# B and C projected for two chunks at a time and copied to SBUF by ScalarE; carry columns copied by GpSimd

## The edit

TensorE issues the B and C projections of two chunks together, after xi of every even chunk. ScalarE copies each of them to SBUF in float32 (four buffers each for B and C), between its copies of xi and z, and VectorE reads them there. The banks of B and C, for the next projections and for the output blocks, now wait for these copies (`bce_done`). The carry columns are copied by GpSimd.

```diff
+    bs = [at(f"bs{i}", T, F32, p_bc[i]) for i in range(4)]
+    cs = [at(f"cs{i}", T, F32, p_cc[i]) for i in range(4)]
...
 # gpsimd
+                for c in range(MC * (NS - 1)):
+                    e.wait_ge(h_done, c + 1)
+                    if c >= MC:
+                        e.wait_ge(hc_done, c - MC + 1)
+                    e.tensor_copy(hcar[:, c % MC:c % MC + 1], hb[c % 3][:, T - 1:T]).then_inc(hc_done, 1)
...
 # tensor
-                            if j == 0:
+                            if j == 0 and mc % 2 == 0:
+
                                 if mc >= 2:
-                                    e.wait_ge(bx_done, MC * s + mc - 1)
-                                    e.wait_ge(t_done, MC * s + mc - 1)
+                                    e.wait_ge(bce_done, 2 * (MC * s + mc))
                                 elif s:
-                                    e.wait_ge(sg_done, 4 * s - 1 + mc)
+                                    e.wait_ge(sg_done, 4 * s)
                                 else:
-                                    e.wait_ge(sl_done, 8 * NS - 2 + 2 * mc)
-                                e.matmul(bank(BB[mc % 2]), WBC[0:64, mc * 128:(mc + 1) * 128],
-                                         bcr[s % 2][0:64, :], start=True, stop=True)
-                                e.matmul(bank(CB[mc % 2]), WBC[64:128, mc * 128:(mc + 1) * 128],
-                                         bcr[s % 2][64:128, :], start=True, stop=True).then_inc(bc_mm, 1)
+                                    e.wait_ge(sl_done, 8 * NS)
+                                for m in (mc, mc + 1):
+                                    e.matmul(bank(BB[m % 2]), WBC[0:64, m * 128:(m + 1) * 128],
+                                             bcr[s % 2][0:64, :], start=True, stop=True)
+                                    e.matmul(bank(CB[m % 2]), WBC[64:128, m * 128:(m + 1) * 128],
+                                             bcr[s % 2][64:128, :], start=True, stop=True).then_inc(bc_mm, 1)
...
-                            e.wait_ge(bx_done, MC * s + 15 + p)
-                            e.wait_ge(t_done, MC * s + 15 + p)
+                            e.wait_ge(bce_done, 2 * MC * (s + 1))
...
 # scalar
-                def carry(c):
-
-                    e.wait_ge(h_done, c + 1)
-                    if c >= MC:
-                        e.wait_ge(hc_done, c - MC + 1)
-                    e.activation(hcar[:, c % MC:c % MC + 1], hb[c % 3][:, T - 1:T], AF.Copy).then_inc(hc_done, 1)
+                def bc_out(c):
+
+                    m = c % MC
+                    e.wait_ge(bc_mm, c + 1)
+                    if c >= 4:
+                        e.wait_ge(t_done, c - 3)
+                    elif c == 3:
+                        e.wait_ge(g_out[2], 16 * 2 * NS)
+                        e.wait_ge(g_out[3], 16 * 2 * NS)
+                    e.activation(bs[c % 4][:], bank(BB[m % 2]), AF.Copy).then_inc(bce_done, 1)
+                    e.activation(cs[c % 4][:], bank(CB[m % 2]), AF.Copy).then_inc(bce_done, 1)
...
                         e.activation(xi[c % 3][:], bank(XZ[q % 3]), AF.Copy).then_inc(xz_done, 1)
+                        if mc % 2 == 0:
+                            bc_out(c)
                         e.wait_ge(xz_mm, q + 2)
                         if c >= 3:
                             e.wait_ge(y_done, c - 2)
                         e.activation(sz[c % 3][:], bank(XZ[(q + 1) % 3]), AF.Silu).then_inc(xz_done, 1)
-                        if s + 1 < NS:
-                            if mc:
-                                carry(c - 1)
-                            if mc == WPRO_AT:
-                                bc_raw(s + 1)
+                        if mc % 2 == 0:
+                            bc_out(c + 1)
+                        if s + 1 < NS and mc == WPRO_AT:
+                            bc_raw(s + 1)
...
 # vector
-                    mc = c % MC
-                    e.wait_ge(bc_mm, c + 1)
+                    e.wait_ge(bce_done, 2 * c + 1)
                     e.wait_ge(xz_done, 2 * c + 1)
                     if c >= 2:
                         e.wait_ge(h_done, c - 1)
-                    e.tensor_tensor(bx[c % 2][:], bank(BB[mc % 2]), xi[c % 3][:], op=ALU.mult).then_inc(bx_done, 1)
+                    e.tensor_tensor(bx[c % 2][:], bs[c % 4][:], xi[c % 3][:], op=ALU.mult).then_inc(bx_done, 1)
...
+                        e.wait_ge(bce_done, 2 * c + 2)
                         if c >= 2:
                             e.wait_ge(u_done, c - 1)
-                        e.tensor_tensor(tb_[c % 2][:], bank(CB[mc % 2]), hb[c % 3][:], op=ALU.mult).then_inc(t_done, 1)
+                        e.tensor_tensor(tb_[c % 2][:], cs[c % 4][:], hb[c % 3][:], op=ALU.mult).then_inc(t_done, 1)
```

More of the change, by code:

```diff
@@ L130, in build_program @@
     gt = [at(f"gt{i}", DM, F32) for i in range(2)]
+    p_lr = top[0]
     lr = at("lr", T, BF16)
@@ L158, in build_program @@
     arep = [at("arep0", T, F32), arep1]
+    p_bc = [p_lr, p_lr + 4096, p_x + 2048, p_gt + 4096]
+    p_cc = [p_lr + 2048, p_x, top[0], p_gt + 6144]
+    bs = [at(f"bs{i}", T, F32, p_bc[i]) for i in range(4)]
+    cs = [at(f"cs{i}", T, F32, p_cc[i]) for i in range(4)]
+    top[0] += 2048
     assert max(top[0], p_end) <= nc.sbuf_usable_end, (top[0], p_end, nc.sbuf_usable_end)
@@ L201, in build_program @@
         fm_done, xz_done, bcr_done = sem("fm_done"), sem("xz_done"), sem("bcr_done")
+        bce_done = sem("bce_done")
         na_done, ex_done, ln_done, a_done = sem("na_done"), sem("ex_done"), sem("ln_done"), sem("a_done")
@@ L717, in _ @@
                         e.activation(sz[c % 3][:], bank(XZ[(q + 1) % 3]), AF.Silu).then_inc(xz_done, 1)
-                        if s + 1 < NS:
-                            if mc:
-                                carry(c - 1)
-                            if mc == WPRO_AT:
-                                bc_raw(s + 1)
+                        if mc % 2 == 0:
+                            bc_out(c + 1)
+                        if s + 1 < NS and mc == WPRO_AT:
+                            bc_raw(s + 1)
                     if s + 1 < NS:
-                        carry(MC * s + MC - 1)
                         decay(s + 1)
```

## The program it belongs to

```python
# x: 8 x 4096 x 1024; one of the 8 on each core
xn = layernorm(x)
# recurrent part
xi, z = split(xn @ W_in)                      # 2048 channels each
proj = xi @ W_xp                              # 1 + 64 + 64 columns
a = exp(-exp(A_log) * softplus(proj[0]))      # one decay for each token
B, C = proj[1:65] @ W_B, proj[65:129] @ W_C   # 64 -> 2048 channels
h[t] = a[t] * h[t-1] + (B * xi)[t]            # scan over the sequence
s = ((C * h + D * xi) * silu(z)) @ W_out
# mixture with low-rank experts, top 2 of 4
g = silu(sum_e w_e * relu(xn @ Wi.T + lora_e) @ Wo.T)
return x + s * g
```

## The kernel as it stood

| | |
|---|---|
| time, median of 3 runs | 1771.23 us |
| profiled execution: time, span of its slowest core | 1771.94 us, 1770.4 us |
| TensorE matmuls busy | 1732.3 us (98%) |
| VectorE busy, whole span | 971.8 us (55%) |
| ScalarE busy, whole span | 451.5 us (26%) |
| GpSimd busy, whole span | 47.3 us (3%) |
| chain that ended last | PE 97%, DMA 2%, DVE 1% |
| mean granted TensorE clock of a core | 0.995 to 0.997 |
| copy of 128x512 float32 out of PSUM on ScalarE (L713, L628) | 597 ns |
| 128x1024 product on VectorE, one operand in PSUM (L862); sum, both in SBUF (L868) | 1225 ns; 1226 ns |
| VectorE: product with B (L848), with C (L949), scan (L940) | 691, 684, 1278 ns |

### Its profile

The page is one execution under the profiler, slowest core; times in us unless marked ns, Lnnn a source line. Parts: engine busy times, 40 slices in busy tenths (PEclk is TensorE's granted clock), DMA queues, the critical chain, the costliest instruction groups (busy, mean ns, idle before and its releaser), DMA issues.

```text
span 1770.4 us, 25993 instructions; the slowest of 8 cores (1765.7 to 1770.4 us)
## 1 busy us (share of the span) xinstructions
PE 1732.3 (98%) x9152; PEld 762.6 (43%) x9152; DVE 971.8 (55%) x1259; ACT 451.5 (26%) x703; POOL 47.3 (3%) x88
## 2 busy tenths in 40 slices
PE   3999999999999999999999999999999999999998
PEld 1344444444444444444444544444444444444443
DVE  3631732714506317327135077777868695959595
ACT  1222222222222222222222122232313131313130
POOL 5000000000000000000002100000000000000000
PEclk9999999999999999999999999999999999999999
DMA  9992021021021020210258771203040404040302
GB/s 176 181 176 78 24 72 36 13 84 36 13 78 31 19 78 25 74 34 13 72 114 160 125 149 71 97 32 136 1 167 1 167 1 167 1 154 14 119 25 96
DMA packets 46239, 137.63 MB, mean 78 GB/s; under 512 B 5536, under 2 KB 5664, under 8 KB 43040
## 3 DMA queue, kind: packets, MB, share of 16 engines
q1 hardware_dynamic: 30816, 100.79, 16.2%
q0 software_dynamic: 15296, 35.18, 12.4%
HBM read 129.18 MB, written 41.94 MB: 97 GB/s over the span
## 4 chain that ended last, share of the span: by engine, by line
PE 97%; DMA 2%; DVE 1%; issue 0%; POOL 0%; ACT 0%; SPq 0%; DVEq 0%; ACTq 0%; POOLq 0%
PE ps L545 26%; PE ps L512 25%; PE ps L469 25%; PE ps L578 12%; PE ps L391 2%; PE ps L556 2%; DMA Bst<-b_stk 1%; PE ps L417 1%; PE ps L355 1%; DMA gt<-x 0%; PE ps L405 0%; PE ps L434 0%; PE ps L426 0%; PE ps L380 0%; PE ps L369 0%; PE ps L382 0%
## 5 line engine op out<-in xcount | busy, mean ns | idle before, releaser
L545 PE MATMUL ps<-xnT,W_in 128*128 128x512 bf16 x2048 | 467.8, 380 | 0.0
L469 PE MATMUL ps<-xnT,WiT 128*128 128x512 bf16 x2048 | 466.4, 381 | 1.2 <-DVE vv L904 0.8
L512 PE MATMUL ps<-WoT,hw 128*128 128x512 bf16 x2048 | 450.0, 379 | 0.0
L512 PEld LDWEIGHTS ps<-WoT,hw 128*128 128x128 bf16 x2048 | 197.6, 98 | 234.2 <-issue 3.6
L469 PEld LDWEIGHTS ps<-xnT,WiT 128*128 128x128 bf16 x2048 | 191.9, 98 | 244.1 <-issue 31.2
L545 PEld LDWEIGHTS ps<-xnT,W_in 128*128 128x128 bf16 x2048 | 189.3, 98 | 238.8 <-issue 29.0
L898 DVE TENSOR_TENSOR hw<-u,w1r 128x2048 bf16<-128x2048 bf16 x64 | 78.4, 1225 | 318.2 <-ACT u L674 318.2
L578 PE MATMUL ps<-W_out,ych 128*128 128x512 bf16 x1024 | 223.5, 379 | 0.0
L674 ACT ACTIVATE u<-ps 128x2048 bf16<-128x2048 f32 x64 | 120.1, 1877 | 262.9 <-PE ps L391 262.9
L904 DVE SCALAR_TENSOR_TENSOR vv<-ps,w2r 128x2048 bf16<-128x2048 f32 x64 | 146.6, 2290 | 18.2 <-PE ps L391 17.9
L578 PEld LDWEIGHTS ps<-W_out,ych 128*128 128x128 bf16 x1024 | 100.2, 98 | 119.2
(11 more groups left out here) (87 smaller groups left out, 662.6 us busy)
## 6 DMA issues: line engine op xcount, KB each, us to landing
xnT<-xnT SPq DMA_DIRECT2D x16, 1024.0 KB, 6.0
g_scr<-gt SPq DMA_DIRECT2D x64, 256.0 KB, 2.0
gld<-g_scr SPq DMA_DIRECT2D x32, 512.0 KB, 3.8
xl<-x SPq DMA_DIRECT2D x32, 512.0 KB, 4.7
out<-xl SPq DMA_DIRECT2D x32, 512.0 KB, 2.9
xld<-x SPq DMA_DIRECT2D x30, 512.0 KB, 5.8
WiT<-wi_t POOLq DMA_DIRECT2D x32, 256.0 KB, 32.5
WoT<-wo_t POOLq DMA_DIRECT2D x8, 1024.0 KB, 78.2
```

The source lines that it names most:

```text
L469: i = e.matmul(P[g % 2][:, j * 512:(j + 1) * 512], WiT[:, c:c + 128], x[:, kc * T:(kc + 1) * T], start=(kc == 0), stop=(kc == KC - 1))
L512: i = e.matmul(bank(u), hw[:, fc * T + p * 128:fc * T + (p + 1) * 128], WoT[:, h * 16384 + fc * 512:h * 16384 + (fc + 1) * 512], start=(fc ...
L545: i = e.matmul(bank(XZ[q % 3]), W_in[:, c:c + 128], x[:, kc * T:(kc + 1) * T], start=(kc == 0), stop=(kc == KC - 1))
```

## Expected

TensorE was taken to bound the changed part; 64 visits saved at 0.21 us give 13.5 us, less one microsecond for VectorE's thin margin: 1771.2 - 12.5 = 1758.7 us, range 1756 to 1767.

## Measured

New time over old: 0.9925, so faster.

| | before | after |
|---|---|---|
| time of the undisturbed runs | 1771.43 us, median of 4 (1771.22 to 1771.84) | 1757.99 and 1758.47 us |
| ratio to before, 95% interval | | 0.9925 (0.9903 to 0.9946) |
| profiled execution: time, span of its slowest core | 1771.94, 1770.4 us | 1758.47, 1756.9 us |
| TensorE matmuls busy | 1732.3 us | 1719.3 us |
| VectorE busy | 971.8 us | 966.8 us |

What follows compares the result with a forecast made beforehand.

Steps and rivals of the forecast that it cites:

- The cost of a visit, read as 0.21 us beyond one matmul step: TensorE, projection stage: a B/C pair costs 0.43 us, one 0.216 step plus about 0.21 entering and leaving the 64-row shape.
- The second pair of a visit as one plain step: TensorE, B/C projections: the second pair costs one plain step, so each of 64 visits saved gives 0.21 us, 13.5 us.
- The prediction's other case: TensorE: second pair's weights load in the open, 0.1 us or so a pair; half the gain, near 1764.5 us.
- VectorE just fits: VectorE, per chunk: 3.73 us of work under the new period of 3.77; operands from SBUF take about the same as PSUM.
- one microsecond off the gain: Forecast total: one microsecond subtracted from the 13.5 us gain for VectorE's thin margin, giving 1771.2 - 12.5 = 1758.7 us.
- Two waits that move but cost nothing: Product with B 0.6 us later on even chunks, absorbed by three buffers; stage-start product with g ends 1396.79, before TensorE's 1397.04.
- The copies bring no time themselves: ScalarE: two copies of about 0.60 us a chunk, 2.4 us with xi and sz in 3.77, narrowly off the path.
- GpSimd's carries as a danger to VectorE: VectorE: disturbed by GpSimd's carry copies and made later by ScalarE's copies, it needs 0.2 us more a chunk.
- The prediction's strongest way to slower: VectorE needs 3.93 us a chunk and sets the pace; 6.4 us on top, 1777.6 us; chance of slower 0.08.

## Review

### Why the prediction was right

Predicted was 1758.7 us, a range of 1756 to 1767 and a chance of 0.84 for faster; measured 1758.2, ratio 0.9925 (0.9903 to 0.9946). The main cause is what was forecast: TensorE, the bound, changes to the 64-row shape and back 64 times instead of 128, and each round trip saved gives 0.21 us, 13.4 us in all by the trace, 13.2 by the device time.

- **The cost of a visit, read as 0.21 us beyond one matmul step.** Right. In the kernel after, two chunks take 7.55 us, before 7.76. With B and C projected one chunk at a time, and all else as after, the time was that of the kernel before (ratio 1.0001), so the gain comes with the grouping, and not with the copies or the carries by themselves. With full-row matmuls in place of the 64-row ones the cost vanished: every matmul stood 0.216 us behind the last, and one or two chunks at a time took the same (ratios 1.0002 and 1.0005). The cost is thus that of going to the 64-row matmuls and back, and not of the waits, the banks or the position in the stream. The first part of the kernel before shows as much for 32 rows: 16 full-row matmuls and one step of four 32-row ones take 3.89 us, where 17 plain steps would take 3.67. The Trainium skill, page "TensorEngine Tiling (Array Packing)", section "Key Properties", says that a change of tiling mode drains TensorE, while going from tile to tile doesn't; the trace agrees, with 0.21 us for a change and its return and nothing for the second pair.
- **The second pair of a visit as one plain step.** Right: it starts 0.22 us after the first. The prediction's other case, in which the second pair's weights load while TensorE stands and half the gain is lost (1764.5 us), didn't come.
- **VectorE just fits.** Right: 3.69 us of work a chunk, where 3.73 was counted, in a period of 3.77. Its products took 688 and 683 ns with B and C in SBUF, 691 and 684 with them in PSUM. The prediction summed 13.5 us (64 x 0.21 is 13.4) and took one microsecond off the gain for this thin margin, a size for which it had no row. No run shows that microsecond: the trace gives 13.4, but the interval of the ratio is nearly 4 us to either side and can't tell 12.5 from 13.5. That the forecast lies within 0.5 us of the measured time is in part luck.
- **Two waits that move but cost nothing.** Right, both: B times xi now starts 1.33 us after ScalarE begins with xi of an even chunk, before 0.77, so 0.56 later where 0.6 was forecast, and no wait of TensorE on VectorE or ScalarE shows at the projections. At a stage's start the last product with g ends 0.25 us before TensorE gets to the pair.
- **The copies bring no time themselves.** They were counted as off the path, and that holds: alone with GpSimd's carries they moved nothing (1.0001). But the gain can't be had without them. Grouping with VectorE still reading PSUM took 1822.7 us beside 1771.7 for the kernel before, ratio 1.0287, since TensorE waited 49 times, 60 us in all, for the product with C of the chunk before. The prediction didn't price that; it said only what the copies cost and not what they make possible.
- **GpSimd's carries as a danger to VectorE.** The prediction's strongest way to slower was 3.93 us of VectorE's work a chunk, in part through these copies. It didn't come: the work was 3.69 us, and with the carries back on ScalarE the ratio was the same, 0.9925.

No run tells what part of the 0.21 us is draining and what part the load of the first weights in the new shape, nor whether a 64-row matmul without a partner on the other half would pay the same; the change needs only the sum for a pair.

### What to carry to other kernels

Where TensorE is busy all the time, take the distance of plain matmuls times their count from the period, and look at what is left: here 0.21 us around each visit to a partial-row shape. The busy share doesn't show it (98% before and after), because the busy time of a matmul, 0.38 us, is longer than a step. Group matmuls of one shape. With one pair of 64-row matmuls to a visit, the visit takes as long as two full-row matmuls (ratio 1.0002 with full rows), so the small shape wins nothing there. Before grouping, ask who frees the banks: an engine with time to spare, which reads them out early, can turn a loss of 51 us into a gain of 13.

### What was not expected of the hardware

The carry copy, one column of 128 float32, took 195 ns on ScalarE and 828 ns in the mean on GpSimd (183 to 1642). In the timeline of the kernel after it ends when VectorE's instructions with two SBUF operands end (L874 ych, L968 tb):

```profile
1321.72 0.67 DVE L874 TENSOR_TENSOR ych<-ub,sz 128x512 bf16<-128x512 f32 x1
...
1322.00 1.04 POOL L358 COPY hcar<-hb 128x1 f32<-128x1 f32 x1 [3.21 <-DVE hb L958]
...
1322.31 0.68 DVE L968 TENSOR_TENSOR tb<-cs,hb 128x512 f32<-128x512 f32 x1
...
1325.63 0.66 DVE L874 TENSOR_TENSOR ych<-ub,sz 128x512 bf16<-128x512 f32 x1
...
1325.91 0.43 POOL L358 COPY hcar<-hb 128x1 f32<-128x1 f32 x1 [2.87 <-DVE hb L958]
```

It ends at 1323.04, 0.05 us after tb, and at 1326.34, 0.05 us after ych. VectorE isn't slowed: ych took 666 ns in the median before and 665 after, tb 684 and 683. With the grouping kept but VectorE reading B and C in PSUM again, so that its products with B and C have only one SBUF operand each, the copy never took longer than 498 ns. There it ends after ych, while tb runs:

```profile
1329.80 0.67 DVE L872 TENSOR_TENSOR ych<-ub,sz 128x512 bf16<-128x512 f32 x1
...
1330.07 0.44 POOL L358 COPY hcar<-hb 128x1 f32<-128x1 f32 x1 [3.44 <-DVE hb L956]
...
1330.38 0.68 DVE L965 TENSOR_TENSOR tb<-ps,hb 128x512 f32<-128x512 f32 x1
```

So most of the 828 ns is waiting behind VectorE, as far as these times show; the shortest copy on GpSimd, 183 ns, is no longer than ScalarE's. No run was made for this alone. The Trainium skill, page "SBUF — State Buffer", section "Who interferes with whom", says that a VectorE instruction with two SBUF inputs and a GpSimd instruction that reads SBUF exclude one another; the traces fit, with 1642 ns at most where tb reads two SBUF operands and 498 where it reads one. The carry has time until its buffer of h is written again, three chunks later, so the 0.8 us cost nothing here (ratio 0.9925 with the carries on either engine).
